# A decoder layer's FFN: copy finished down banks out at once, spread the down matmuls over all tiles, form the low part of h on GpSimd

**Profile.** How to read it: one execution, slowest core, us unless ns; L and a number is a source line. 1 busy time by engine, 2 the same in 40 slices (tenths; PEclk the granted TensorE clock), 3 DMA queues, 4 the chain that set the end, 5 groups by cost and what they waited for, 6 DMA issues and landing times. The chain is left out here.

```text
span 822.7 us, 16810 instructions
## 1 busy us (share of the span) xinstructions
PE 725.4 (88%) x5774; PEld 413.0 (50%) x5774; DVE 620.2 (75%) x1021; ACT 433.9 (53%) x683; POOL 317.7 (39%) x345
## 2 busy tenths in 40 slices
PE   4577999999999999999877538889999899999997
PEld 3244655555555555555445213224454445455576
DVE  4798887778887778887897755999866886677641
ACT  3144756666656666656565434774445344544521
POOL 0233342444443444443341213994333433344321
PEclk9799999999999999999998658999999899999999
DMA  8600000000000000000000000000000100010011
GB/s 283 200 11 1 12 3 2 1 1 0 1 1 0 1 1 0 1 1 0 5 8 7 0 0 2 1 0 2 1 1 1 52 0 1 1 51 2 1 65 38
DMA packets 17337, 15.54 MB, mean 19 GB/s; under 512 B 10751, under 2 KB 11018, under 8 KB 17294
## 3 DMA queue, kind: packets, MB, share of 16 engines
q1 hardware_dynamic: 17294, 14.98, 5.7%
HBM read 10.59 MB, written 4.19 MB: 18 GB/s over the span
## 5 line engine op out<-in xcount | busy, mean ns | idle before, releaser
L1195 PE MATMUL bank<-w_high,v_gu 128*128 128x512 f16 x352 | 139.0, 395 | 17.7 <-DVE gate L1245 7.5
L1245 DVE SCALAR_TENSOR_TENSOR gate<-bank,s_gu,gate 128x512 f32<-128x512 f32 x132 | 97.8, 742 | 54.9 <-PE bank L1196 51.7
L1196 PE MATMUL bank<-w_low,v_gu 128*128 128x512 f16 x352 | 137.3, 390 | 0.0
L703 DVE TENSOR_REDUCE xneg_max<-bank 128x8 f32<-128x1024 f32 x64 | 78.3, 1223 | 13.2 <-PE bank L416 12.5
L1345 POOL TENSOR_TENSOR up_last<-up,up_last 128x512 f32<-128x512 f32 x44 | 56.4, 1281 | 79.6 <-ACT up_last L1280 70.8
L1195 PEld LDWEIGHTS bank<-w_high,v_gu 128*128 128x128 f16 x352 | 34.7, 98 | 98.8 <-issue 29.2
L860 ACT ACTIVATE xprob<-bank 128x1024 f32<-128x1024 f32 x64 | 65.6, 1025 | 33.3 <-PE bank L423 33.3
L1335 POOL TENSOR_TENSOR h<-gate,up_last 128x512 f32<-128x512 f32 x44 | 60.4, 1372 | 45.5 <-ACT gate L1285 44.7
L1280 ACT ACTIVATE up_last<-bank,s_gu 128x512 f32<-128x512 f32 x44 | 30.3, 688 | 89.3 <-PE bank L1196 89.3
L371 PE MATMUL bank<-w_high,z_high 128*128 128x512 f16 x192 | 74.1, 386 | 1.5 <-DVE z_low L744 1.5
L373 PE MATMUL bank<-w_high,z_low 128*128 128x512 f16 x192 | 73.7, 384 | 0.0
(11 more groups left out here) (145 smaller groups left out, 1604.9 us busy)
## 6 DMA issues: line engine op xcount, KB each, us to landing
out<-ctx_all SPq DMA_DIRECT2D x16, 256.0 KB, 2.1
x_all<-in_x SPq DMA_DIRECT2D x1, 3584.0 KB, 20.8
raw_w<-in_L_attn_Wqkv_w SPq DMA_DIRECT2D x3, 1024.0 KB, 8.7
bias<-in_L_attn_Wqkv_b SPq DMA_DIRECT2D x1, 768.0 KB, 12.5
words<-in_L_ffn_gate_up_packed SPq DMA_DIRECT2D x11, 64.0 KB, 2.2
x_all<-in_x SPq DMA_DIRECT2D x1, 512.0 KB, 11.7
xq_stack<-xmax_rows SPq DMA_DIRECT2D x32, 4.0 KB, 1.8
words<-in_L_ffn_down_packed SPq DMA_DIRECT2D x11, 32.0 KB, 2.3
```

Source lines behind the costliest of these rows:

```text
L703: nc.vector.tensor_reduce(xneg_max[:].rearrange("p (u h) -> p u h", u=2)[:, :, XG * j:XG * (j + 1)], x01[:].rearrange("p (u g k) -> p u g ...
L1195: nc.tensor.matmul(unit_bank(n, m)[:], values, z_high[:, n % 2, g, :], start=True, stop=False)
L1196: nc.tensor.matmul(unit_bank(n, m)[:], values, z_low[:, n % 2, g, :], start=False, stop=True).then_inc(t_pe.sem, 1)
L1245: nc.vector.scalar_tensor_tensor(acc[:, slot, :], unit_bank(n, m)[:], s_gu[:, w * IT:(w + 1) * IT, :][:, it, g:g + 1], acc[:, slot, :], AL ...
```

**Timings so far.**

| what | value |
|---|---|
| median of three runs | 824.02 us (821.91 to 825.15) |
| the profiled execution, its own time | 824.46 us |
| span of that execution in the trace | 822.7 us |
| mean granted TensorE clock, share of full | 0.953 |
| TensorE matmul busy | 725.4 us, 88% |
| VectorE busy | 620.2 us, 75% |
| ScalarE busy | 433.9 us, 53% |
| GpSimd busy | 317.7 us, 39% |

**Reference program.**

```python
w_gu = _dequant_fp4(gate_up_packed, gate_up_scales, 128)   # [2*1408, 512]
w_down = _dequant_fp4(down_packed, down_scales, 128)       # [512, 1408]
gate_up = jnp.einsum('bsh,oh->bso', x, w_gu)               # x here is _layernorm(x)
gate, up = (gate_up[..., :I], gate_up[..., I:])            # I = 1408
h = jax.nn.silu(gate) * up
y = jnp.einsum('bsi,hi->bsh', h, w_down)
rms = jnp.sqrt(jnp.mean(y * y, axis=-1, keepdims=True) + EPS)
return y / rms                                             # added to x by the caller
```

**Change tried.** When the last down matmul of a bank is done, ScalarE copies the bank to `y_out` in SBUF; the next y waits for that copy. The squares, the inverse and the outputs are computed from `y_out` in later tiles of the turn (tiles 0 to 3, 4, and 6 to 9). The down matmuls of tile i of turn n - 1 now stand between the units of tile i of turn n, for all i. The low part of h is computed by GpSimd, in front of the product of the next tile. The tile loop is unrolled. The down projection of turn 3 keeps its form.

```diff
-        h_dve = Steps(sem("hidden_dve"), "low")
+        l_pool = Steps(sem("hidden_low"), "low")
+        y_act = Steps(sem("y_taken"), " ".join(f"y{c}" for c in range(GB)))
...
-            for it in range(PEEL):
+            for it in range(IT):
                 tile(n, it, (n * IT + it) % 2)
-            with engine.Fori(0, (IT - PEEL) // 2) as i:
-                for it in (PEEL, PEEL + 1):
-                    tile(n, i * 2 + it, (n * IT + it) % 2)
...
+        OUT_FIRST = 6
...
             if i == 0:
-                pe.wait_ge(*(o_dve.after(n - 1, f"out{c}") if n else unit_done(IT - 1, UNITS[b_y + c])))
+                pe.wait_ge(*(y_act.after(n - 1, f"y{c}") if n else unit_done(IT - 1, UNITS[b_y + c])))
...
                 for m, unit in enumerate(UNITS):
-                    if n and it >= 2 and m % 2 == 0:
-                        pe_down(pe, n - 1, it - 1, m // 2)
+                    if n and m % 2 == 0:
+                        pe_down(pe, n - 1, it, m // 2)
...
-                if n and it == 1:
-                    for c in range(GB):
-                        pe_down(pe, n - 1, 0, c)
-            if n:
-                for c in range(GB):
-                    pe_down(pe, n - 1, IT - 1, c)
...
+            y = y_out[:, c, :] if n < NG - 1 else y_bank(n, c)[:]
+            nc.vector.scalar_tensor_tensor(y_out[:, c, :], y, inv_rms[:, c:c + 1], x_all[:, b, :],
+                                           ALU.mult, ALU.add).then_inc(o_dve.sem, 1)
...
-                    if unit == "u1":
-                        if before(n, it, 2)[0] >= 0:
-                            hidden_low(*before(n, it, 2), slot)
-                if isinstance(it, int) and it == 0 and n >= 2:
-                    dve_out(dve, n - 2)
...
+                if n >= 2 and 0 <= it - OUT_FIRST < GB:
+                    dve_out(dve, n - 2, it - OUT_FIRST)
...
+        def act_take(act, n, c):
+            act.wait_ge(*d_pe.after(n * IT + IT - 1, f"y{c}"))
+            if n:
+                act.wait_ge(stored[c], n * 16)
+            nc.scalar.copy(y_out[:, c, :], banks[b_y + c][:]).then_inc(y_act.sem, 1)
...
+                if n and it == IT - 1:
+                    act_take(act, n - 1, 0)
                 if before(n, it, 2)[0] >= 0:
                     hidden_high(*before(n, it, 2), slot)
-                if isinstance(it, int) and it == 0 and n >= 2:
-                    act_squares(act, n - 2)
...
+                if n and it == IT - 1:
+                    act_take(act, n - 1, 1)
+                    act_take(act, n - 1, 2)
                 scaled(n, it, f"u{KD - 1}", up_last[:, slot, :])
+                if n and it == IT - 1:
+                    act_take(act, n - 1, 3)
+                if n >= 2 and it < GB:
+                    act_squares(act, n - 2, it)
...
-                pool.wait_ge(*h_dve.after(at - 2, "low"))
                 nc.gpsimd.tensor_tensor(h[:, slot, :], gate[:, slot, :], up_last[:, slot, :], ALU.mult).then_inc(h_pool.sem, 1)
+
+            def hidden_low(n, it, slot):
+                pool.wait_ge(*h_act.after(n * IT + it, "high"))
+                pool.wait_ge(*d_pe.after((n - 1) * IT + it, "y3"))
+                nc.gpsimd.tensor_tensor(h_low[:, it, :], h[:, slot, :], h_high[:, it, :], ALU.subtract).then_inc(l_pool.sem, 1)
...
+                if before(n, it, 2)[0] >= 0:
+                    hidden_low(*before(n, it, 2), slot)
                 if before(n, it, 1)[0] >= 0:
                     product(*before(n, it, 1), 1 - slot)
...
+                if n >= 2 and it == GB:
+                    pool_inverse(pool, n - 2)
...
-                if n >= 2:
-                    pool_inverse(pool, n - 2)
```

More of the change, by code:

```diff
@@ L1125, in unit_done @@
             return (t_act if unit in BY_ACT else t_dve).after(at, unit)
-        PEEL = 7
         def tiles(engine, n, tile):
-            for it in range(PEEL):
+            for it in range(IT):
                 tile(n, it, (n * IT + it) % 2)
-            with engine.Fori(0, (IT - PEEL) // 2) as i:
-                for it in (PEEL, PEEL + 1):
-                    tile(n, i * 2 + it, (n * IT + it) % 2)
         def before(n, it, tiles):
-            return (n, it - tiles) if not isinstance(it, int) or it >= tiles else (n - 1, it - tiles + IT)
+            return (n, it - tiles) if it >= tiles else (n - 1, it - tiles + IT)
         Z_UNIT = 5
         Z_FIRST = 2
+        OUT_FIRST = 6
         def next_z(n, it):
-            c = it - Z_FIRST if isinstance(it, int) else -1
+            c = it - Z_FIRST
             return (n + 1) * GB + c if 1 <= n < NG - 1 and 0 <= c < GB else None
@@ L1154, in pe_down @@
             if c == 0:
-                pe.wait_ge(*h_dve.after(n * IT + i, "low"))
+                pe.wait_ge(*l_pool.after(n * IT + i, "low"))
                 pe.wait_ge(*s_pool.after(i, "low"))
             if i == 0:
-                pe.wait_ge(*(o_dve.after(n - 1, f"out{c}") if n else unit_done(IT - 1, UNITS[b_y + c])))
+                pe.wait_ge(*(y_act.after(n - 1, f"y{c}") if n else unit_done(IT - 1, UNITS[b_y + c])))
             tokens = slice(c * P, (c + 1) * P)
@@ L1200, in pe_turn_ffn, with dve_out @@
                     pe_transposed(pe, b, fz[:, b % 2], banks[b_z])
-                if n and it == 1:
-                    for c in range(GB):
-                        pe_down(pe, n - 1, 0, c)
-            if n:
-                for c in range(GB):
-                    pe_down(pe, n - 1, IT - 1, c)
[L1208 to L1215, removed]
+        def dve_out(dve, n, c):
+            b = n * GB + c
+            dve.wait_ge(*(o_pool.after(n, "inv") if n < NG - 1 else last_pool.after(0, f"inv{c}")))
+            if n == NG - 1:
+                dve.wait_ge(stored[c], n * 16)
+            y = y_out[:, c, :] if n < NG - 1 else y_bank(n, c)[:]
+            nc.vector.scalar_tensor_tensor(y_out[:, c, :], y, inv_rms[:, c:c + 1], x_all[:, b, :],
+                                           ALU.mult, ALU.add).then_inc(o_dve.sem, 1)
         def dve_turn_ffn(dve, n):
[L1218 to L1221, removed]
             def norm_next(b):
@@ L1246, in tile @@
                                                    acc[:, slot, :], ALU.mult, ALU.add).then_inc(t_dve.sem, 1)
-                    if unit == "u1":
-                        if before(n, it, 2)[0] >= 0:
-                            hidden_low(*before(n, it, 2), slot)
-                if isinstance(it, int) and it == 0 and n >= 2:
-                    dve_out(dve, n - 2)
[L1252 to L1255, removed]
+                low_next(next_z(n, it))
+                tokens_next(next_z(n, it + 1))
+                norm_next(next_z(n, it + 2))
+                if n >= 2 and 0 <= it - OUT_FIRST < GB:
+                    dve_out(dve, n - 2, it - OUT_FIRST)
             if n < NG:
@@ L1258, in dve_turn_ffn, with act_squares @@
             else:
[L1259 to L1269, removed]
+                for c in range(GB):
+                    dve_out(dve, n - 2, c)
+                for c in range(GB):
+                    dve_out(dve, n - 1, c)
+        def act_take(act, n, c):
[3 more added lines that the diff above has]
+            nc.scalar.copy(y_out[:, c, :], banks[b_y + c][:]).then_inc(y_act.sem, 1)
+        def act_squares(act, n, c):
+            act.wait_ge(*(y_act.after(n, f"y{c}") if n < NG - 1 else last_pe.after(0, f"y{c}")))
+            act.wait_ge(*(o_act.after(n, f"squares{c - 1}") if c else o_act.after(n - 1, f"squares{GB - 1}")))
+            act.wait_ge(*o_pool.after(n - 1, "mean"))
+            y = y_out[:, c, :] if n < NG - 1 else y_bank(n, c)[:]
+            nc.scalar.activation(squares, y, ACT.Square, accum_out=sum_sq[:, c:c + 1]).then_inc(o_act.sem, 1)
         def act_turn_ffn(act, n):
@@ L1308, in act_turn_ffn @@
                 hidden_high(n - 1, IT - 1, (n * IT + 1) % 2)
-                act_squares(act, n - 2)
-                act_squares(act, n - 1)
+                for c in range(GB):
+                    act_squares(act, n - 2, c)
+                for c in range(GB):
+                    act_squares(act, n - 1, c)
         def pool_inverse(pool, n):
@@ L1333, in product @@
                 pool.wait_ge(*t_pool.after(at, "up"))
-                pool.wait_ge(*h_dve.after(at - 2, "low"))
                 nc.gpsimd.tensor_tensor(h[:, slot, :], gate[:, slot, :], up_last[:, slot, :], ALU.mult).then_inc(h_pool.sem, 1)
+            def hidden_low(n, it, slot):
+                pool.wait_ge(*h_act.after(n * IT + it, "high"))
+                pool.wait_ge(*d_pe.after((n - 1) * IT + it, "y3"))
+                nc.gpsimd.tensor_tensor(h_low[:, it, :], h[:, slot, :], h_high[:, it, :], ALU.subtract).then_inc(l_pool.sem, 1)
             def tile(n, it, slot):
                 at = n * IT + it
-                if isinstance(it, int) and next_z(n, it + 1) is not None:
+                if next_z(n, it + 1) is not None:
                     pool_rstd(pool, next_z(n, it + 1), n_dve, n_pool, frstd, fvar)
```

(12 more changed lines are left out.)

**Outcome.** Run time went down by 1.7%.

| | before | changed |
|---|---|---|
| median | 823.9 us (821.91 to 825.15, 4 runs) | 809.52 us (808.03 to 812.14, 4 runs) |
| ratio, 95% interval | 1 | 0.9832 (0.9811 to 0.9852) |
| profiled execution: span, mean granted clock | 822.7 us, 0.953 | 809.7 us, 0.957 |

The account below looks back on a forecast made before the run. The prediction took TensorE as the limit in turns 1 to 3 wherever it isn't held up, and GpSimd in turn 0. It summed 824 - 21 + 5 = 808 us, with a range of 799 to 819.

Parts of the forecast that it names:

- two terms: The forecast's gain of 21 us in turns 1 to 3 and its loss of 5 us in turn 0.
- The change takes both away: At turn changes: removes the hold-up by squares and outputs of ScalarE, VectorE and banks, and tiles 0 and 1's missing down matmuls.
- 28 us lost, 7 kept, 21 gained: Turns 1 to 3: 237 us against 209 undisturbed; 7 of the 28 us stay for token transposes and last-tile friction.
- the stretch from 550 us: About 550 to 787 us, taken as turns 1 to 3: 958 matmuls in 237 us, 28 us of them lost.
- The last tile, feared for its four copies: Last tile, where ScalarE has four more copies: new friction, sharing the 7 us kept with waits at the next tokens' transposes.
- Turn 0 pays 5 us: Turn 0: four GpSimd operations of 1.24 us make 4.96 us a tile instead of 4.52; 5 us lost.
- the price for all of 11 tiles: Turn 0: GpSimd limits the turn, 0.45 us lost in each of 11 tiles, or 5 us.
- VectorE loses the low part: Turns 1 to 3: VectorE no longer forms the low part of h; listed within the 21 us gain, without its own size.
- The rival, GpSimd's operations at 1.73 us each: GpSimd's operations stay up to 1.73 us in turn 0, 16 us lost; ends near 827 us; chance of slower 0.04.
- 824 - 21 + 5: Whole kernel: 824 us before, less 21 gained in turns 1 to 3, plus 5 lost in turn 0, makes 808 us.

**Why the prediction was right: the turn changes, with two terms too large that partly cancelled.**

The main cause of the gain is that TensorE no longer stalls at the turn changes. The FFN took 14.9 us less (320.4 to 305.5 us). The changes from turn 1 to 2 and from 2 to 3 (the last tile of a turn and the first two of the next, the same 84 matmuls) went from 26.2 and 23.9 us to 18.9 us each, 12.3 us together; the change from turn 0 to 1, with the last down block, gave 2.3 us, the tiles behind 2.4 us, and turn 0's own tiles cost 2.2 us.

**"The change takes both away": right for two of the three things named.** The prediction put the loss down to squares and outputs in a burst, to the banks that they held, and to the lack of down matmuls to fill the waits. With the down matmuls back in their old place, the changed kernel took 818.5 us and its FFN 8.5 us more, so that is what spreading them is worth. The kernel before, with nothing but the low part of h moved to GpSimd, stays at 824.4 us, 14.8 us of FFN time above the changed kernel. These two kernels place the down matmuls alike, and differ in that one has the burst from the banks and the other early copies with late squares and outputs (and an unrolled loop): that is the other 6.3 us. Neither part alone explains the result. The held banks by themselves cost TensorE no wait: in the kernel before it was nowhere in turns 1 to 3 idle for over 0.15 us in front of a down matmul. The early copy matters because the code can then place down matmuls in a turn's first tile, and the outputs late.

**How the burst stalled TensorE, not said in the prediction:** before, GpSimd's inverse waited for four squares, the product of h stood behind the inverse, ScalarE waited 1.56 us for that product and TensorE 1.64 us for ScalarE; then the granted clock was 0.64 for 6 us, which held 19 matmuls where the changed kernel issues 29 at 1.00. The clock cost about as much as the waits: over the whole change to turn 2, 26.2 us and so 7.3 us too long, TensorE was idle for 3.5 us in four waits, and the granted clock was 0.87 on the mean, which makes 26.2 x 0.13 = 3.4 us, an estimate. The burst put back alone into the changed kernel took 818.8 us and 8.4 us of FFN time, of which squares and inverse without the outputs cost only 1.1 us. That is no measure of the burst before: read from SBUF beside GpSimd's work, the four outputs took 5.8 and 6.8 us at the two changes, against 2.7 us from the banks. A burst of outputs from the banks with the down matmuls spread was not tried, so it is not shown that the burst costs anything there.

**"28 us lost, 7 kept, 21 gained": 18.2 measured.** At the undisturbed 6.29 us, the 33 tiles of turns 1 to 3 take 207.6 us. Before they took 231.8 us and 2.75 us for the 12 matmuls behind them, 26.9 us too much; now 216.3 us, 8.7 us too much. The terms in the sum missed by 1 us in the loss and by nearly 2 us in what stays: the stretch from 550 us held 2.5 us of turn 0, and the tiles that prepare tokens still take 7.3 us and more, where TensorE waits 4.4 us in eight waits for the low parts of the transposed tokens. The last tile, feared for its four copies, takes the undisturbed 6.3 us. In the tiles that prepare tokens the squares, where they precede ScalarE's cast, cost 0.6 us a tile in two tiles of turn 2, which the run with the squares at the turn's start showed by its 7.3 us instead of 7.9.

**"Turn 0 pays 5 us": 3.4 measured, and almost nothing net.** GpSimd did become the limit, at 4.91 us a tile against 4.52. But the first three tiles (5.1, 3.5 and 3.5 us in both kernels) don't run at GpSimd's pace, so ten tiles pay 2.2 us, and with tile 10 the turn goes from 50.2 to 53.6 us. With the low part back on VectorE in turn 0 alone the kernel took 810.1 us and the FFN 305.0 us against 305.5: the first tile of turn 1 then takes 7.9 us instead of 6.3. The step that missed is the price for all of 11 tiles, with nothing given back behind them.

**"VectorE loses the low part": worth 3.9 us** in the tiles that prepare tokens, by the run with the low part back on VectorE in all turns (812.6 us). The prediction named it and gave it no size of its own. Moved alone to GpSimd in the kernel before, it gained 3.6 us in those tiles and nothing in all (824.4 us), as turn 0 and a turn change took as much back.

**The rival, GpSimd's operations at 1.73 us each, did not come:** they took 1.26 us each in turn 0, the product too. It had been slow there because VectorE formed the low part, reading SBUF twice, at the same time; with that gone from VectorE it fell from 1.73 to 1.26 us, and with the low part back on VectorE in all turns it took 1.72 us again. The move removed the cause of the slow product together with adding the work.

The sum was 824 - 21 + 5; with the measured terms it is 824 - 18.2 + 3.4 = 809.2 us. The gain was 2.8 us too large and the loss 1.6 us too large, so part of the closeness is luck.

**What to carry to other kernels.**

Where a ring of engines stalls at a stage change, look both for the burst in front of the chain and for independent work that the waiting engine could issue meanwhile: here the burst taken apart was worth 6.3 us and the work spread behind it 8.5 us. Where a wait can't be avoided, count the slower clock behind it too: here it cost about as much again. Moving an operation changes what it reads and what runs beside it, so time it in its new place. Price a slower engine only in the tiles where it sets the pace, and then look at what happens behind them. Work spread over tiles with room is free only where nothing urgent stands behind it on its engine.

**What the runs showed of the hardware.**

VectorE's output operation with two SBUF inputs took 0.74 us where GpSimd was idle at its start (tiles 6 to 9 of the changed kernel; GpSimd's addition began 0.5 us later and took 1.35 us). It took 1.75 to 1.77 us, four in 6.81 us, beside GpSimd's tensor operations in the run with squares, inverse and outputs in a burst, and these went from 1.27 to 1.73 us. In the run with the low part back on VectorE in all turns, the outputs of tiles 6 to 9 began beside GpSimd's addition and took 1.59 to 1.79 us. From the banks, with one SBUF input, the operation took 0.74 us beside GpSimd's product and addition, and these 1.26 to 1.28 us. The Trainium skill ("SBUF — State Buffer", section "Who interferes with whom") states that a VectorE instruction with two SBUF inputs contends with a GpSimd instruction that reads SBUF, and that one with at most one SBUF input does not, outside VectorE's 2-port modes; the traces agree, with those numbers. So the copy of y out of a bank made the outputs liable to this, and their place, where GpSimd waits, kept them at 0.74 us:

```profile
679.49 0.75 DVE L1231 SCALAR_TENSOR_TENSOR gate<-bank,s_gu,gate 128x512 f32<-128x512 f32 x1 [0.16 <-PE bank L1193]
680.16 0.74 DVE L1205 SCALAR_TENSOR_TENSOR ctx_all<-ctx_all,inv_rms,x_all 128x512 f32<-128x512 f32 x1
680.69 1.36 POOL L1349 TENSOR_TENSOR up_last<-up,up_last 128x512 f32<-128x512 f32 x1 [1.67 <-ACT up_last L1269]
```

TensorE's clock at the start of turn 1 went with turn 0's pace, in one profiled execution of each kernel: in the three kernels with VectorE's low parts in turn 0 (the kernel before, and the changed kernel with them moved back in all turns or in turn 0 alone; tiles of 4.5 us, TensorE idle for 2.3 us behind the last in the third of them) the granted clock was 0.51 to 0.56 from 554 to 557 us, while in the five with GpSimd's (tiles of 4.9 us) it stayed at 1.00, although the changed kernel's matmuls paused for 2.7 us. Its two levels are 1.2 and 2.4 GHz; matmuls of 512 columns started 0.42 to 0.43 us apart at the lower and 0.22 us apart at the higher. Why the denser turn 0 ended with the lower clock was not found.
